# A message-passing kernel with its four engines' steps written out by hand: the order inside a step is changed

## The chip, the cores and the metric

The kernel runs on one core of a Trainium2 chip. The core has TensorE (matrix products into PSUM; its weight loads are a queue of their own, PEld in the rows), VectorE (DVE), ScalarE (ACT), GpSimd (POOL) and SyncE (SP), each with its own instruction stream; they meet only at semaphores. The metric is the device time of one execution in microseconds.

## The reference

A graph layer over 1250 nodes and 20000 edges, followed by a mixture-of-experts layer. The part that matters here is the one over the edges:

```python
edge_feat = jnp.concatenate([x[src], x[dst], edge_attr], axis=-1)   # 512 + 512 + 64
h = mish(edge_feat @ W1 + b1)                                       # 20000 x 512
messages = mish(h @ W2 + b2)                                        # 20000 x 512
agg = jax.ops.segment_sum(messages, dst, num_segments=x.shape[0])
u = mish(jnp.concatenate([x, agg], axis=-1) @ W3 + b3)
out = u @ W4 + b4
y = x + out
# layer norm of y, residual, and the expert layer: outside the change
```

mish(x) is x * tanh(softplus(x)).

## The kernel before, in words

The program has four stages: a prologue (the tables x @ W1 for source and destination rows, the split of weights, the places of the edges), the edge phase, the node phase and the expert layer. The change is in the edge phase alone (`edge_phase`, from line 610).

The edges are cut into 166 tiles of 128, taken two at a time: 83 pairs. Every pair goes through a pipeline that is longer than one step, so a step s works on several pairs at once. The names of the pairs in a step: p = s is in its first linear layer, r = s - 1 in the end of the first mish, g = s - 2 in the second linear layer, f = s - 3 in the end of the second mish, m = s - 4 in the sum over destinations, o = s - 5 in what is left of it, n = s + 1 is being prepared.

What a pair goes through:

- SP loads its indices and edge attributes (lines 681, 683).
- POOL gathers rows of the source table (line 698, two indirect transfers) and adds rows of the destination table onto them (line 705, two more, with an addition in the transfer), into one of three buffers.
- TensorE transposes the edge attributes (line 893), ScalarE copies them to `eaT` (line 745), VectorE subtracts the rounded half to get its low part (line 777). TensorE transposes the gathered rows in two halves of four (`gathered_bank`, line 832) and adds the products with the attribute weights (lines 866, 867).
- Mish is exp (line 729), min and + 1 (VectorE, line 809, "inc1"), square, ln, copy of `eaT` for the next pair, exp with -1 (lines 738, 740, 745, 748), and (a - 1) * x on VectorE (line 782, "h").
- h is split into a rounded part hTh (line 802) and the rest hTl (line 814), since the product with W2 is made of three: hTh W2h, hTh W2l (`hi_tile`) and hTl W2h (`lo_tile`), for each of the two tiles of the pair.
- The second mish is lines 735, 817 ("inc2"), 751, 754, 757 and 805 ("msg").
- msg is rounded to msg_hi (line 822). The rest, msg_lo, is taken for the pair's first tile by VectorE (line 797) and for its second by POOL (line 713). With a one-hot matrix of local destinations (lines 786, 791) TensorE sums the messages (lines 878, 879), and VectorE adds the two sums to `agg` (line 770). Which rows of `agg` these are is read from SBUF into a register of VectorE first (`value_load`, line 765).

PSUM is full: `ps_1` holds the first layer of two pairs and the sums share it, `ps_2` holds the second layer of two pairs. So TensorE's transposes of a pair wait until VectorE has added up the sums that were in the same half of `ps_1` (semaphore `summed`, line 859).

The order inside a step is the order of the code for each engine. There is no scheduler behind it: an engine that waits holds up all that stands behind it in its own stream.

Of the kernel before, what the change touches and what calls it, by code (L numbers as in the profile page):

```python
# [14 lines left out]
ALU = mybir.AluOpType  # L15
# [594 lines left out]
def edge_phase(nc, T):  # L610
# [8 lines left out]
    with ctx:  # L619
# [32 lines left out]

        FIRST, LAST = -5, PAIRS + 4

# [34 lines left out]
        def _(pool):  # L689
            for s in range(FIRST, LAST + 1):  # L690
                p = s + 2
                if exists(p):
# [4 lines left out]
                    for j in range(2):  # L697
                        pool.indirect_dma_start(out=gath[:, k, j, :], out_offset=None, in_=src_table[:, :],  # L698
                                                in_offset=bass.IndirectOffsetOnAxis(ap=idx_sl[:, p % IN, j, 0:1], axis=0)).then_inc(src_gath[k], 16)
                p = s + 1  # L700
                if exists(p):
                    k = p % GA
                    pool.wait_ge(*loaded(src_gath, GA, p, 32))
                    for j in range(2):
                        pool.indirect_dma_start(out=gath[:, k, j, :], out_offset=None, in_=dst_table[:, :],  # L705
                                                in_offset=bass.IndirectOffsetOnAxis(ap=idx_sl[:, p % IN, j, 1:2], axis=0),
                                                compute_op=ALU.add).then_inc(both_gath[k], 16)
                p = s - 4
                if exists(p):
# [9 lines left out]
        def _(act):  # L719
            nc.scalar.preload_act_table_set(EXP_LN_SET)  # L720

            for s in range(FIRST, LAST + 1):
                p, g, n = s, s - 2, s + 1
                a1, a2 = act1[:, p % 2], act2[:, g % A2]
                if exists(p):
# [15 lines left out]
                if exists(n):  # L741
                    act.wait_ge(S["eaT_ps"], n + 1)
                    if n >= 2:
                        act.wait_ge(S["lin1_ps"], n - 1)
                    nc.scalar.activation(eaT[:, n % 2, :], ps_1[:, n % 2, 0, :], ACT.Copy).then_inc(S["eaT_hi"], 1)
                if exists(p):
                    act.wait_ge(S["ln1"], p + 1)
                    nc.scalar.activation(a1, a1, ACT.Exp, scale=-1.0).then_inc(S["quot1"], 1)  # L748
                if exists(g):
                    act.wait_ge(S["inc2"], g + 1)  # L750
                    nc.scalar.activation(a2, a2, ACT.Square).then_inc(S["sq2"], 1)  # L751
                if exists(g):
                    act.wait_ge(S["sq2"], g + 1)
                    nc.scalar.activation(a2, a2, ACT.Ln, bias=half_col[:], scale=0.5).then_inc(S["ln2"], 1)  # L754
                if exists(g):
                    act.wait_ge(S["ln2"], g + 1)
                    nc.scalar.activation(a2, a2, ACT.Exp, scale=-1.0).then_inc(S["quot2"], 1)  # L757
                for w in act_parts.get(s, ()):
# [4 lines left out]
        def _(dve):  # L763
# [8 lines left out]
            for s in range(FIRST, LAST + 1):  # L772
                p, r, g, f, m, o, l = s, s - 1, s - 2, s - 3, s - 4, s - 5, s + 2
                a1, h, a2, a3, a4 = act1[:, p % 2], act1[:, r % 2], act2[:, g % A2], act2[:, f % A2], act2[:, m % A2]
                if exists(p):
                    dve.wait_ge(S["eaT_hi"], p + 1)
                    nc.vector.tensor_tensor(eaT[EDIM:, p % 2, :], ps_1[EDIM:, p % 2, 0, :], f32(eaT[EDIM:, p % 2, :]), ALU.subtract).then_inc(S["eaT_lo"], 1)
                if exists(o):
                    add_sums(o, 1)
                if exists(r):  # L780
# [6 lines left out]
                if exists(m):  # L787
                    dve.wait_ge(S["dst_ready"], m + 1)
                    if m >= 2:
                        dve.wait_ge(S["sum_ps"], m - 1)  # L790
                    nc.vector.tensor_tensor(onehot[:, m % 2], iota_n[:].unsqueeze(1).to_broadcast([P, 2, NE]),
                                            dloc[:, 2 * m:2 * m + 2].unsqueeze(2).to_broadcast([P, 2, NE]), ALU.is_equal).then_inc(S["onehot_ready"], 1)
                if exists(m):
                    dve.wait_ge(S["msg_hi_ready"], m + 1)
                    if m >= 2:
                        dve.wait_ge(S["sum_ps"], m - 1)
                    nc.vector.tensor_tensor(msg_lo[:, m % 2, 0], a4[:, 0], f32(msg_hi[:, m % 2, 0]), ALU.subtract).then_inc(S["msg_lo0_ready"], 1)
                if exists(r):
# [11 lines left out]
                if exists(m):  # L810
                    add_sums(m, 0)
                if exists(r):
                    dve.wait_ge(S["h_hi"], r + 1)
                    nc.vector.tensor_tensor(hTl[:, r % 2], h, f32(hTh[:, r % 2]), ALU.subtract).then_inc(S["h_lo"], 1)  # L814
                if exists(g):
                    dve.wait_ge(S["exp2"], g + 1)
                    nc.vector.tensor_scalar(a2, a2, EXP_MAX, 1.0, ALU.min, ALU.add).then_inc(S["inc2"], 1)  # L817
                if exists(f):
                    if f >= 2:
                        dve.wait_ge(S["sum_ps"], f - 1)  # L820
                    dve.wait_ge(S["msg_ready"], f + 1)
                    nc.vector.tensor_copy(msg_hi[:, f % 2], a3).then_inc(S["msg_hi_ready"], 1)  # L822
                for w in dve_parts.get(s, ()):
                    dve.wait_ge(S["w3_hi"], hi_order.index(w) + 1)
                    nc.vector.tensor_tensor(w3l[:, w, :], w_raw[:, w, :], f32(w3h[:, w, :]), ALU.subtract).then_inc(S["w3_lo"], 1)

        @block.tensor
        def _(pe):
# [21 lines left out]
            for s in range(FIRST, LAST + 1):  # L850
                p, n, r, g, m = s, s + 1, s - 1, s - 2, s - 4
                if exists(g):
                    hi_tile(g, 0)
                if exists(p):
                    pe.wait_ge(*loaded(both_gath, GA, p, 32))
                    pe.wait_ge(S["eaT_lo"], p + 1)
                    gathered_bank(p, 0)
                    if p >= 5:
                        pe.wait_ge(S["summed"], (p - 4) * 2)
                    gathered_bank(p, 1).then_inc(S["gath_read"], 1)  # L860
                if exists(g):
                    pe.wait_ge(S["h_lo"], g + 1)
                    lo_tile(g, 0)
                if exists(p):
# [21 lines left out]
                if exists(n):  # L886
# [886 lines left out]
```

## Time and profile before

| | us |
|---|---|
| median of 3 executions | 1303.34 (1301.61 to 1305.69) |
| profiled execution | 1305.69 |
| its span | 1304.1 |
| TensorE busy, share of the span | 1121.5 (86%) |
| VectorE busy | 986.5 (76%) |
| ScalarE busy | 875.0 (67%) |
| POOL busy | 734.9 (56%) |

Busy times say how full an engine is over the whole program; the edge phase lasts from about 140 to 920 us and is fuller than the mean. What matters in it is which wait ends last in a step, and that is read from the engines' instructions in order of time. A POOL instruction's duration contains time in which it waits for its turn. "Idle before" with "issue" behind it is time for which the profile shows no releaser.

### The profile page before, as it was taken

Reading aid. Unit: us, or ns where it says so; the run is one execution under the profiler, and the core shown is the slowest. Engines: PE = TensorE matmul, PEld = TensorE weight load, DVE = VectorE, ACT = ScalarE, POOL = GpSimd, SP = SyncE. Lnnn points to the kernel's source line nnn. Section 1 sums busy time; section 2 is a strip of 40 time slices with the busy share of each in tenths; the row PEclk is TensorE's granted clock in tenths of the full one; section 3 lists DMA queues with packets and bytes.
Section 4 is the critical chain, followed back from the end, with each engine's and each line's share of the span. In section 5 each row is a group of like instructions: output and inputs, shape, how many; then the busy total and the mean of one; then the engine's idle time right before and its main releaser. Section 6 shows DMA issues by size and latency. Waiting matters only on the chain. (4 is left out here: it accounts for less than half of the span.)

```text
span 1304.1 us, 21085 instructions
## 1 busy us (share of the span) xinstructions
PE 1121.5 (86%) x5823; PEld 912.0 (70%) x5824; DVE 986.5 (76%) x1793; ACT 875.0 (67%) x1061; POOL 734.9 (56%) x589
## 2 busy tenths in 40 slices
PE   0993699999999999999999999999479985679972
PEld 0762577888887888888888888888357764568851
DVE  2931389999999999999999999999737776643373
ACT  1310499999999999999999999999435441433340
POOL 1331677787877777777877778773211210744310
PEclk9997799999999999999999999999679995689965
DMA  5443766666666666676666666664010112634452
GB/s 149 161 164 87 154 131 127 127 127 129 126 126 127 126 130 126 128 128 128 126 129 127 130 126 126 126 123 105 16 50 26 46 48 90 193 106 115 126 188 84
DMA packets 137306, 153.49 MB, mean 118 GB/s; under 512 B 79293, under 2 KB 87884, under 8 KB 137129
## 3 DMA queue, kind: packets, MB, share of 16 engines
q0 software_dynamic: 40912, 101.69, 37.1%
q1 hardware_dynamic: 96281, 50.65, 14.8%
q8 instruction: 42, 0.69, 0.2%
q14 instruction: 55, 0.45, 0.1%
q10 hardware_dynamic: 16, 0.02, 0.0%
HBM read 141.73 MB, written 15.66 MB: 121 GB/s over the span
## 5 line engine op out<-in xcount | busy, mean ns | idle before, releaser
L698 POOL DMA_INDIRECT gath<-src_table,idx_sl x166 | 223.8, 1348 | 147.7 <-PE ps L832 86.5
L705 POOL DMA_INDIRECT gath<-dst_table,idx_sl x166 | 273.2, 1645 | 50.4 <-issue 50.4
L837 PE MATMUL ps<-W2h,hTh 128*128 128x512 f32 x664 | 263.0, 396 | 0.0
L837 PE MATMUL ps<-W2l,hTh 128*128 128x512 f32 x664 | 262.9, 396 | 0.0
L837 PE MATMUL ps<-W2h,hTl 128*128 128x512 f32 x664 | 188.5, 405 | 0.0
L713 POOL TENSOR_TENSOR msg_lo<-act,msg_hi 128x512 fp32r<-128x512 f32 x83 | 153.0, 1843 | 34.1 <-DVE msg_hi L822 34.1
L770 DVE TENSOR_TENSOR agg<-agg,ps 125x512 f32 x166 | 114.0, 687 | 58.2 <-issue 44.1
L837 PEld LDWEIGHTS ps<-W2l,hTh 128*128 128x128 f32 x664 | 125.1, 188 | 29.4
L837 PEld LDWEIGHTS ps<-W2h,hTh 128*128 128x128 f32 x664 | 125.5, 189 | 26.3
L729 ACT ACTIVATE act<-ps 128x1024 f32<-128x1024 f32 x83 | 85.2, 1027 | 72.8 <-issue 46.9
L832 PE MATMUL ps<-ident,gath 128*128 128x128 f32 x664 | 103.7, 282 | 29.0 <-DMA gath<-dst_table,idx_sl 14.9
L837 PEld LDWEIGHTS ps<-W2h,hTl 128*128 128x128 f32 x664 | 113.0, 189 | 15.5
L832 PEld LDWEIGHTS ps<-ident,gath 128*128 128x128 f32 x664 | 77.5, 142 | 58.3 <-DVE agg L770 26.6
L805 DVE SCALAR_TENSOR_TENSOR act<-act,ps 128x1024 f32<-128x1024 f32 x83 | 100.6, 1212 | 2.4 <-issue 1.3
L782 DVE SCALAR_TENSOR_TENSOR act<-act,ps 128x1024 f32<-128x1024 f32 x83 | 100.8, 1214 | 2.1 <-ACT act L748 2.1
L814 DVE TENSOR_TENSOR hTl<-act,hTh 128x1024 fp32r<-128x1024 f32 x83 | 101.0, 1217 | 0.0
L740 ACT ACTIVATE act<-act,half_col 128x1024 f32<-128x1024 f32 x83 | 95.8, 1154 | 2.7
L754 ACT ACTIVATE act<-act,half_col 128x1024 f32<-128x1024 f32 x83 | 95.6, 1152 | 2.7
L738 ACT ACTIVATE act<-act 128x1024 f32<-128x1024 f32 x83 | 88.1, 1062 | 3.8 <-DVE act L809 2.7
L757 ACT ACTIVATE act<-act 128x1024 f32<-128x1024 f32 x83 | 88.1, 1062 | 2.6
L751 ACT ACTIVATE act<-act 128x1024 f32<-128x1024 f32 x83 | 87.0, 1049 | 3.5 <-DVE act L817 3.5
L748 ACT ACTIVATE act<-act 128x1024 f32<-128x1024 f32 x83 | 87.4, 1054 | 0.0
(315 smaller groups left out, 2580.7 us busy)
## 6 DMA issues: line engine op xcount, KB each, us to landing
f_w_raw<-in_L_ffn_w_dram SPq DMA_DIRECT2D x32, 512.0 KB, 4.7
ea_sl<-ea_scr SPq DMA_DIRECT2D x332, 32.0 KB
ea_scr<-in_edge_attr_dram POOLq DMA_DIRECT2D x1, 5000.0 KB
w_raw<-in_L_gnn_W_dram SPq DMA_DIRECT2D x3, 1024.0 KB, 18.7
idx_sl<-idx_scr SPq DMA_DIRECT2D x166, 1.5 KB
gath<-src_table,idx_sl POOLq DMA_INDIRECT x166
gath<-dst_table,idx_sl POOLq DMA_INDIRECT x166
x_raw<-in_x_dram SPq DMA_DIRECT2D x5, 500.0 KB
```

Of the source, the lines that this page charges most:

```text
L698: pool.indirect_dma_start(out=gath[:, k, j, :], out_offset=None, in_=src_table[:, :], in_offset=bass.IndirectOffsetOnAxis(ap=idx_sl[:, p % ...
L705: pool.indirect_dma_start(out=gath[:, k, j, :], out_offset=None, in_=dst_table[:, :], in_offset=bass.IndirectOffsetOnAxis(ap=idx_sl[:, p % ...
L713: nc.gpsimd.tensor_tensor(msg_lo[:, p % 2, 1], act2[:, p % A2, 1], f32(msg_hi[:, p % 2, 1]), ALU.subtract).then_inc(S["msg_lo1_ready"], 1)
L738: nc.scalar.activation(a1, a1, ACT.Square).then_inc(S["sq1"], 1)
L740: nc.scalar.activation(a1, a1, ACT.Ln, bias=half_col[:], scale=0.5).then_inc(S["ln1"], 1)
L754: nc.scalar.activation(a2, a2, ACT.Ln, bias=half_col[:], scale=0.5).then_inc(S["ln2"], 1)
L770: nc.vector.tensor_tensor(row, row, sums(p)[0:NB, j, :], ALU.add).then_inc(S["summed"], 1)
L782: nc.vector.scalar_tensor_tensor(out=h, in0=h, scalar=1.0, in1=ps_1[:, r % 2], op0=ALU.subtract, op1=ALU.mult).then_inc(S["h_ready"], 1)
L805: nc.vector.scalar_tensor_tensor(out=a3, in0=a3, scalar=1.0, in1=ps_2[:, f % 2], op0=ALU.subtract, op1=ALU.mult).then_inc(S["msg_ready"], 1)
L814: nc.vector.tensor_tensor(hTl[:, r % 2], h, f32(hTh[:, r % 2]), ALU.subtract).then_inc(S["h_lo"], 1)
L832: ins = nc.tensor.matmul(ps_1[:, p % 2, d, j * P:(j + 1) * P], lhsT=gath[:, p % GA, j, d * P:(d + 1) * P], rhs=ident[:], is_transpose=True ...
L837: return nc.tensor.matmul(ps_2[:, p % 2, j, :], part[:, p % 2, d, j * P:(j + 1) * P], weights[:, d, :], start=False, stop=last)
```

## The change

The streams of POOL, ScalarE, VectorE and TensorE get another order in the edge phase, and the borders of a step are drawn elsewhere. The diff, cut to the parts that are moved:

```diff
-        FIRST, LAST = -5, PAIRS + 4
+        FIRST, LAST = -5, PAIRS + 3
...
         def _(pool):
             for s in range(FIRST, LAST + 1):
-                p = s + 2
+                p = s + 1
+                if exists(p):
...
+                        pool.indirect_dma_start(out=gath[:, k, j, :], out_offset=None, in_=dst_table[:, :],
...
+                p = s + 3
                 if exists(p):
...
-                p = s + 1
-                if exists(p):
...
-                        pool.indirect_dma_start(out=gath[:, k, j, :], out_offset=None, in_=dst_table[:, :],
...
-                p = s - 4
+                p = s - 3
                 if exists(p):
                     pool.wait_ge(S["msg_hi_ready"], p + 1)
...
+                if exists(f):
+                    act.wait_ge(S["ln2"], f + 1)
+                    nc.scalar.activation(a3, a3, ACT.Exp, scale=-1.0).then_inc(S["quot2"], 1)
...
+                if exists(g):
+                    act.wait_ge(S["inc2"], g + 1)
+                    nc.scalar.activation(a2, a2, ACT.Square).then_inc(S["sq2"], 1)
                 if exists(p):
                     act.wait_ge(S["ln1"], p + 1)
                     nc.scalar.activation(a1, a1, ACT.Exp, scale=-1.0).then_inc(S["quot1"], 1)
                 if exists(g):
-                    act.wait_ge(S["inc2"], g + 1)
-                    nc.scalar.activation(a2, a2, ACT.Square).then_inc(S["sq2"], 1)
...
-                if exists(r):
-                    dve.wait_ge(S["h_hi"], r + 1)
-                    nc.vector.tensor_tensor(hTl[:, r % 2], h, f32(hTh[:, r % 2]), ALU.subtract).then_inc(S["h_lo"], 1)
-                if exists(g):
-                    dve.wait_ge(S["exp2"], g + 1)
-                    nc.vector.tensor_scalar(a2, a2, EXP_MAX, 1.0, ALU.min, ALU.add).then_inc(S["inc2"], 1)
                 if exists(f):
...
                     nc.vector.tensor_copy(msg_hi[:, f % 2], a3).then_inc(S["msg_hi_ready"], 1)
+                if exists(g):
+                    dve.wait_ge(S["exp2"], g + 1)
+                    nc.vector.tensor_scalar(a2, a2, EXP_MAX, 1.0, ALU.min, ALU.add).then_inc(S["inc2"], 1)
+                if exists(r):
+                    dve.wait_ge(S["h_hi"], r + 1)
+                    nc.vector.tensor_tensor(hTl[:, r % 2], h, f32(hTh[:, r % 2]), ALU.subtract).then_inc(S["h_lo"], 1)
+                if exists(n):
+                    dve.wait_ge(S["eaT_hi"], n + 1)
+                    nc.vector.tensor_tensor(eaT[EDIM:, n % 2, :], ps_1[EDIM:, n % 2, 0, :], f32(eaT[EDIM:, n % 2, :]), ALU.subtract).then_inc(S["eaT_lo"], 1)
+                if exists(m):
+                    add_sums(m, 1)
+                if exists(f):
+                    dve.wait_ge(S["msg_hi_ready"], f + 1)
+                    nc.vector.tensor_tensor(msg_lo[:, f % 2, 0], a3[:, 0], f32(msg_hi[:, f % 2, 0]), ALU.subtract).then_inc(S["msg_lo0_ready"], 1)
...
                 if exists(g):
                     pe.wait_ge(S["h_lo"], g + 1)
-                    lo_tile(g, 0)
+                    lo_tile(g, 1)
...
                 if exists(g):
-                    lo_tile(g, 1).then_inc(S["lin2_ps"], 1)
+                    lo_tile(g, 0).then_inc(S["lin2_ps"], 1)
...
+                if exists(r):
+                    hi_tile(r, 0)
+                if exists(n):
+                    pe.wait_ge(*loaded(both_gath, GA, n, 32))
+                    pe.wait_ge(S["eaT_lo"], n + 1)
+                    gathered_bank(n, 0)
```

`hi_tile(g, 0)`, the first half of the gathered transposes and VectorE's subtraction for `eaT` stood at the head of the next step before and stand at the end of this one now, which leaves them at the same place of the cycle.

VectorE from the first sum of a step on, in the middle of the edge phase. `act` is the buffer of either mish, `agg` the running sums; line 814 is hTl, 817 inc2, 822 msg_hi, 777 the low part of eaT. Before:

```order
L770 TENSOR_TENSOR agg<-agg,ps 125x512
L814 TENSOR_TENSOR hTl<-act,hTh 128x1024
L817 TENSOR_SCALAR act<-act 128x1024
L822 CAST msg_hi<-act 128x1024
L777 TENSOR_TENSOR eaT<-ps,eaT 64x256
L765 TENSOR_LOAD block_i
L765 ISA x2
L770 ISA
L770 TENSOR_TENSOR agg<-agg,ps 125x512
L782 SCALAR_TENSOR_TENSOR act<-act,ps 128x1024
L786 TENSOR_TENSOR dloc<-idx_sl,block_off 128x2
L791 TENSOR_TENSOR onehot<-iota_n,dloc 128x252
```

And now (line 806 is msg_hi, 809 inc2, 812 hTl, 815 eaT, 820 VectorE's part of msg_lo, 779 onehot, 783 h):

```order
L770 TENSOR_TENSOR agg<-agg,ps 125x512
L806 CAST msg_hi<-act 128x1024
L809 TENSOR_SCALAR act<-act 128x1024
L812 TENSOR_TENSOR hTl<-act,hTh 128x1024
L815 TENSOR_TENSOR eaT<-ps,eaT 64x256
L765 TENSOR_LOAD block_i
L765 ISA x2
L770 ISA
L770 TENSOR_TENSOR agg<-agg,ps 125x512
L820 TENSOR_TENSOR msg_lo<-act,msg_hi 128x512
L779 TENSOR_TENSOR onehot<-iota_n,dloc 128x252
L783 SCALAR_TENSOR_TENSOR act<-act,ps 128x1024
```

msg_hi has moved from the end of this half to its head, with inc2 and hTl behind it; after the second sum h comes behind the low part of msg and the one-hot matrix.

POOL at the same place, before:

```order
L698 DMA gath<-src_table,idx_sl 128x512 x2
L705 DMA gath<-dst_table,idx_sl 128x512 x2
L713 TENSOR_TENSOR msg_lo<-act,msg_hi 128x512
L698 DMA gath<-src_table,idx_sl 128x512 x2
L705 DMA gath<-dst_table,idx_sl 128x512 x2
```

And now (696 is the gather from the destination table, 706 the one from the source table):

```order
L706 DMA gath<-src_table,idx_sl 128x512 x2
L713 TENSOR_TENSOR msg_lo<-act,msg_hi 128x512
L696 DMA gath<-dst_table,idx_sl 128x512 x2
L706 DMA gath<-src_table,idx_sl 128x512 x2
L713 TENSOR_TENSOR msg_lo<-act,msg_hi 128x512
```

The subtraction of line 713 stood behind the gathers from the destination table and stands ahead of them now, behind those from the source table.

## Rows read from the trace of the kernel before

**Rows 1.** Busy times in a stretch: start:end, length, PE, PEld, DVE, ACT, POOL, PEclk, DMA share, GB/s.

```profile
400.00:500.00 100.00, 98.68 (x512) 80.45 (x511) 91.72 (x139) 92.08 (x98) 79.50 (x54) 1.00 0.65 128
```

**Rows 2.** Timeline of ACT: start, us, engine, line, op, out<-in, count [idle before]; steps 5 and 81.

```profile
173.84 1.03 ACT L729 ACTIVATE act<-ps 128x1024 f32<-128x1024 f32 x1
...
887.01 1.03 ACT L729 ACTIVATE act<-ps 128x1024 f32<-128x1024 f32 x1 [0.97 <-PE ps L867]
```

**Rows 3.** Timeline of ACT, one undisturbed step.

```profile
511.60 1.03 ACT L729 ACTIVATE act<-ps 128x1024 f32<-128x1024 f32 x1 [0.64 <-issue]
...
515.77 0.39 ACT L745 ACTIVATE eaT<-ps 128x256 fp32r<-128x256 f32 x1
...
520.97 1.03 ACT L729 ACTIVATE act<-ps 128x1024 f32<-128x1024 f32 x1 [0.65 <-issue]
```

**Rows 4.** Timeline of PEld in that step; waits of PEld, 300 to 900: total, times, longest.

```profile
518.39 0.42 PEld L832 LDWEIGHTS ps<-ident,gath 128*128 128x128 f32 x4 [0.37 <-DVE agg L770]
...
PEld ps L832 <- DVE agg L770: 21.8, 59, 0.7
```

**Rows 5.** Timeline of ACT, the last two steps.

```profile
896.03 1.02 ACT L729 ACTIVATE act<-ps 128x1024 f32<-128x1024 f32 x1 [0.29 <-PE ps L867]
...
905.07 1.03 ACT L729 ACTIVATE act<-ps 128x1024 f32<-128x1024 f32 x1 [0.29 <-PE ps L867]
```

**Rows 6.** Timeline of DVE in the step of rows 3.

```profile
513.57 0.69 DVE L770 TENSOR_TENSOR agg<-agg,ps 125x512 f32 x1
514.17 1.22 DVE L814 TENSOR_TENSOR hTl<-act,hTh 128x1024 fp32r<-128x1024 f32 x1
515.31 0.69 DVE L817 TENSOR_SCALAR act<-act 128x1024 f32<-128x1024 f32 x1
515.91 0.68 DVE L822 CAST msg_hi<-act 128x1024 fp32r<-128x1024 f32 x1
516.62 0.43 DVE L777 TENSOR_TENSOR eaT<-ps,eaT 64x256 fp32r<-64x256 f32 x1
517.65 0.69 DVE L770 TENSOR_TENSOR agg<-agg,ps 125x512 f32 x1 [0.60 <-issue]
...
519.79 0.68 DVE L797 TENSOR_TENSOR msg_lo<-act,msg_hi 128x512 fp32r<-128x512 f32 x1
...
522.12 0.68 DVE L809 TENSOR_SCALAR act<-act 128x1024 f32<-128x1024 f32 x1
```

**Rows 7.** Line 765, register loads: count, ns min/median/max, first and last start.

```profile
L765 DVEq TENSOR_LOAD <-block_i x1: 947/947/947, 516.2 to 516.2; - x1
...
L765 DVEq TENSOR_LOAD <-block_i x1: 300/300/300, 891.6 to 891.6; - x1
```

**Rows 8.** Timeline of POOL, from a dst gather of that step to the next.

```profile
515.73 1.68 POOL L705 DMA_INDIRECT gath<-dst_table,idx_sl  x1 [0.30 <-issue]
...
519.85 1.49 POOL L698 DMA_INDIRECT gath<-src_table,idx_sl  x1 [1.11 <-PE ps L832]
...
525.10 1.70 POOL L705 DMA_INDIRECT gath<-dst_table,idx_sl  x1 [0.30 <-issue]
526.25 1.87 POOL L713 TENSOR_TENSOR msg_lo<-act,msg_hi 128x512 fp32r<-128x512 f32 x1
```

**Rows 9.** Timelines of DVE and POOL where both read SBUF.

```profile
631.43 1.08 DVE L786 TENSOR_TENSOR dloc<-idx_sl,block_off 128x2 f32<-128x2 int32 x1
...
924.68 2.35 DVE L825 TENSOR_TENSOR w1l_w3l<-w_raw,w1h_w3h 128x512 fp32r<-128x512 f32 x2
...
924.84 1.64 POOL L713 TENSOR_TENSOR msg_lo<-act,msg_hi 128x512 fp32r<-128x512 f32 x1 [2.50 <-DVE msg_hi L822]
```

**Rows 10.** The same in the prologue.

```profile
42.30 4.11 POOL L341 COPY xn_op<-xn_all 125x512 f32<-125x512 f32 x2 [1.00 <-issue]
...
43.12 2.81 DVE L430 TENSOR_SCALAR xn_all<-x_raw,mv,rs 125x512 f32<-125x512 f32 x6
...
46.43 1.27 DVE L461 TENSOR_SCALAR below<-dst_i 125x160 f32<-125x160 int32 x4
```

More of the change, by code:

```diff
@@ L690, in _ @@
             for s in range(FIRST, LAST + 1):
-                p = s + 2
+                p = s + 1
+                if exists(p):
+                    k = p % GA
+                    pool.wait_ge(*loaded(src_gath, GA, p, 32))
+                    for j in range(2):
+                        pool.indirect_dma_start(out=gath[:, k, j, :], out_offset=None, in_=dst_table[:, :],
+                                                in_offset=bass.IndirectOffsetOnAxis(ap=idx_sl[:, p % IN, j, 1:2], axis=0),
+                                                compute_op=ALU.add).then_inc(both_gath[k], 16)
+                p = s + 3
                 if exists(p):
@@ L699, in _ @@
                                                 in_offset=bass.IndirectOffsetOnAxis(ap=idx_sl[:, p % IN, j, 0:1], axis=0)).then_inc(src_gath[k], 16)
-                p = s + 1
-                if exists(p):
-                    k = p % GA
-                    pool.wait_ge(*loaded(src_gath, GA, p, 32))
-                    for j in range(2):
-                        pool.indirect_dma_start(out=gath[:, k, j, :], out_offset=None, in_=dst_table[:, :],
-                                                in_offset=bass.IndirectOffsetOnAxis(ap=idx_sl[:, p % IN, j, 1:2], axis=0),
-                                                compute_op=ALU.add).then_inc(both_gath[k], 16)
-                p = s - 4
+                p = s - 3
                 if exists(p):
@@ L722, in _ @@
             for s in range(FIRST, LAST + 1):
-                p, g, n = s, s - 2, s + 1
-                a1, a2 = act1[:, p % 2], act2[:, g % A2]
+                p, g, f, n = s, s - 2, s - 3, s + 1
+                a1, a2, a3 = act1[:, p % 2], act2[:, g % A2], act2[:, f % A2]
+                if exists(f):
+                    act.wait_ge(S["ln2"], f + 1)
+                    nc.scalar.activation(a3, a3, ACT.Exp, scale=-1.0).then_inc(S["quot2"], 1)
                 if exists(p):
@@ L749, in _ @@
                 if exists(g):
-                    act.wait_ge(S["inc2"], g + 1)
-                    nc.scalar.activation(a2, a2, ACT.Square).then_inc(S["sq2"], 1)
-                if exists(g):
                     act.wait_ge(S["sq2"], g + 1)
                     nc.scalar.activation(a2, a2, ACT.Ln, bias=half_col[:], scale=0.5).then_inc(S["ln2"], 1)
-                if exists(g):
-                    act.wait_ge(S["ln2"], g + 1)
-                    nc.scalar.activation(a2, a2, ACT.Exp, scale=-1.0).then_inc(S["quot2"], 1)
                 for w in act_parts.get(s, ()):
@@ L772, in _ @@
             for s in range(FIRST, LAST + 1):
[L773 to L779, printed above, removed]
+                p, r, g, f, m, n, l = s, s - 1, s - 2, s - 3, s - 4, s + 1, s + 2
+                a1, h, a2, a3 = act1[:, p % 2], act1[:, r % 2], act2[:, g % A2], act2[:, f % A2]
+                if exists(m):
+                    dve.wait_ge(S["dst_ready"], m + 1)
+                    if m >= 2:
+                        dve.wait_ge(S["sum_ps"], m - 1)
+                    nc.vector.tensor_tensor(onehot[:, m % 2], iota_n[:].unsqueeze(1).to_broadcast([P, 2, NE]),
+                                            dloc[:, 2 * m:2 * m + 2].unsqueeze(2).to_broadcast([P, 2, NE]), ALU.is_equal).then_inc(S["onehot_ready"], 1)
                 if exists(r):
@@ L786, in _ @@
                     nc.vector.tensor_tensor(dloc[:, 2 * l:2 * l + 2], idx_sl[:, l % IN, :, 2], block_off[:, 2 * l:2 * l + 2], ALU.subtract).then_inc(S["dst_ready"], 1)
[L787 to L797, printed above, removed]
                 if exists(r):
@@ L811, in _ @@
                     add_sums(m, 0)
-                if exists(r):
-                    dve.wait_ge(S["h_hi"], r + 1)
-                    nc.vector.tensor_tensor(hTl[:, r % 2], h, f32(hTh[:, r % 2]), ALU.subtract).then_inc(S["h_lo"], 1)
-                if exists(g):
-                    dve.wait_ge(S["exp2"], g + 1)
-                    nc.vector.tensor_scalar(a2, a2, EXP_MAX, 1.0, ALU.min, ALU.add).then_inc(S["inc2"], 1)
                 if exists(f):
@@ L822, in _ @@
                     nc.vector.tensor_copy(msg_hi[:, f % 2], a3).then_inc(S["msg_hi_ready"], 1)
+                if exists(g):
[7 more added lines that the diff above has]
+                    nc.vector.tensor_tensor(eaT[EDIM:, n % 2, :], ps_1[EDIM:, n % 2, 0, :], f32(eaT[EDIM:, n % 2, :]), ALU.subtract).then_inc(S["eaT_lo"], 1)
+                if exists(m):
+                    add_sums(m, 1)
+                if exists(f):
+                    dve.wait_ge(S["msg_hi_ready"], f + 1)
+                    nc.vector.tensor_tensor(msg_lo[:, f % 2, 0], a3[:, 0], f32(msg_hi[:, f % 2, 0]), ALU.subtract).then_inc(S["msg_lo0_ready"], 1)
                 for w in dve_parts.get(s, ()):
@@ L851, in _ @@
                 p, n, r, g, m = s, s + 1, s - 1, s - 2, s - 4
-                if exists(g):
-                    hi_tile(g, 0)
                 if exists(p):
-                    pe.wait_ge(*loaded(both_gath, GA, p, 32))
-                    pe.wait_ge(S["eaT_lo"], p + 1)
-                    gathered_bank(p, 0)
                     if p >= 5:
```

## The prediction

> **What bounds the kernel now.** I read the page first, then one stretch of the edge phase by engine, the waits in it, and one step of every engine in order of time. In the edge phase TensorE is busy 98.7 of 100 us at a granted clock of 1.00 (2.4 GHz) [rows 1]. From the fifth exponential of line 729 to the 81st, 76 steps take 887.01 - 173.84 = 713.2 us [rows 2], 9.38 us a step, and an undisturbed step takes 520.97 - 511.60 = 9.37 [rows 3]. So the 83 pairs are over half of the kernel, and the change is worth what it does to one step, times 76.
>
> TensorE is not quite the bound. Its weight loads for the second half of the gathered transposes wait 0.37 us for VectorE's second sum (line 770) in the step shown, and 59 times between 300 and 900 us [rows 4]. What it does without that wait is in the trace too: in the last steps the exponentials follow each other at 905.07 - 896.03 = 9.04 [rows 5].
>
> The chain that closes a step starts at E = 511.60, the exponential of line 729: three more functions and the copy of line 745 (to 516.16) [rows 3], then on VectorE the small subtraction of line 777, the register load of line 765 with its register work, the second sum at 517.65 [rows 6], on TensorE the weight load at 518.39 [rows 4], and 2.58 us of matmuls to the next E at 520.97. The register load took 0.947 us there and 0.300 at 891.6 [rows 7]; that is why the sum comes late. VectorE runs without a hole except 0.60 us ahead of that sum [rows 6]. POOL has 1.11 us to spare in a step, in its wait for the transposes [rows 8].
>
> **The change part by part.** Nothing is added or taken away in a step: the same instructions stand in another order, and many of the edits only draw the step's border elsewhere. TensorE's cycle stays, except that the two low tiles change places (four matmuls each, same operands and sizes): nothing. ScalarE swaps the square of pair g with the last exponential of pair p. Both are about 1 us, their inputs are there in time, and ScalarE waits 0.65 us for TensorE in any case [rows 3]: nothing. The loop ends one step earlier; that step held only the last sum: nothing.
>
> On VectorE the second half of a step was, by start: sum 513.57, hTl 514.17, inc2 515.31, msg_hi 515.91, eaT 516.62 [rows 6]. Now it is sum, msg_hi, inc2, hTl, eaT. With the distances of those rows (0.60 for the sum, inc2 and msg_hi, 1.14 for hTl) and E as zero: sum at 1.97, msg_hi at 2.57, inc2 at 3.17, hTl at 3.77, eaT at 4.91, where it was 5.02. The half after the second sum keeps its content (522.12 - 517.65 = 4.47); hTh now stands only behind dloc and waits for h to end, for which I take 0.07. Taken alone, VectorE loses nothing, and the step would stay near 9.4 or fall.
>
> But POOL's line 713 moves too. Before, POOL issued two src gathers and two dst gathers, then the subtraction msg_lo, which fell beside eaT, the sum and h on VectorE; these read PSUM. Now the subtraction stands ahead of the dst gathers. POOL reaches it about 1.13 after the second src gather (526.25 - 525.10 is that distance for a dst gather [rows 8]), at E + 1.8, or E + 2.3 where the dst gathers push it back, and waits for msg_hi, whose end is at 2.57 + 0.68 = 3.25. So it is released right behind msg_hi, and beside it on VectorE run inc2 and hTl, from SBUF to SBUF.
>
> What such a meeting costs, the trace shows in the tail. At 924.84 the same POOL subtraction is released 0.08 after msg_hi's end, and VectorE follows with two subtractions of line 825, each with two SBUF inputs [rows 9]. Alone one has 0.68 and the next starts 0.60 after it (line 797 has the same shape [rows 6]), 1.28 for two; here the pair takes 2.35. POOL waited out the first, ended at 924.84 + 1.64 = 926.48, and held the second back by 2.35 - 1.28 = 1.07 us. And dloc, two columns wide, takes 1.08 at 631.43 behind a running msg_lo [rows 9].
>
> The Trainium skill (SBUF — State Buffer, section Who interferes with whom) has a rule for this: a VectorE instruction with two SBUF inputs contends with a GpSimd instruction that reads SBUF, a cast or tensor_scalar in its two-port mode contends too, and the order of issue decides who blocks. The trace agrees with the first part by the 1.07. By the last part POOL, issued ahead of hTl, gets the port first, which is the sum below; were DMA descriptors the only thing that VectorE could disturb, it would be 9.04.
>
> The sum: POOL's subtraction starts at 3.25 + 0.08, waits out inc2 and ends 1.64 later, at 4.97. hTl (its pair in the tail ended 927.03, 0.55 after POOL, 0.13 less than the 0.68 it has alone) ends at 4.97 + 1.22 - 0.13 = 6.06. eaT starts 0.08 before that, at 5.98. The second sum starts 0.35 after eaT, at 6.33; the register load, which follows the ScalarE copy at 4.56, is through by 4.56 + 0.95 + 0.55 = 6.06, so it no longer counts. The sum takes 0.69, TensorE follows in 0.05 and needs 2.58 to the next E: 9.65. The step goes from 9.37 to 9.65. The bounds are 9.04 (no collision) and 9.37 + 1.07 = 10.44 (none of the blocked time hidden); of the 1.07, 0.11 comes back by the earlier eaT and the rest by the late load, whose place the blocked time takes. I take the collision, because its row is the same POOL instruction released by the same VectorE instruction. 76 x 0.28 = +21 us.
>
> POOL's own content is 9.37 - 1.11 = 8.26 us a step, over a us below 9.65, and the dst gathers, now issued from about E + 5.1 to E + 8.7, land long before the transposes that need them (a step later, at + 6.4). No cost while that us is there. VectorE's own round is 7.83 from the first sum to the next inc1, 1.07 and 0.60: 9.50, just below.
>
> Against the profiled execution's 1305.69 (span 1304.1) this gives 1327. That run is the highest of the three, 2.35 over the median of 1303.34; against the median it is 1303.3 + 21 = 1324.
>
> **Rivals.** First: VectorE keeps its port from inc2 to hTl, and POOL's subtraction runs behind hTl, beside eaT and the sum. For it: at 43.12 six VectorE instructions of line 430 run back to back in 2.81 us, while the second of two POOL copies waits among them (4.11 us for the two). Against it: at 46.43 four small ones of line 461, 160 columns each, take 1.27, 0.32 each against 0.47 for the 512 columns of the six, so something gets in between them [rows 10]. Then eaT is at 4.91, the register load is quick if no dst gather is being issued at that time (the 0.947 one fell into 515.73 to 517.41, the second dst gather; now the subtraction is there), the sum starts by 5.50 and ends by 6.2, ahead of the 6.4 at which TensorE comes to its second half. TensorE is the bound at 9.04: -0.33 x 76 = -25 us, 1278. Chance 0.24. It decides as soon as hTl's mean stays under 1.3 us.
>
> Second: no change. The collision is shorter and takes just the hole: 9.37, 1303. Chance 0.06.
>
> Third: the step's first register load gets slow as well, because the dst gathers now end closer to it. The first sum is then 0.63 later, with the collision on top: 10.3, +70, 1373. For it: the 0.947 [rows 7]. Against it: the last dst gather has been issued 2 us before that load. Chance 0.08.
>
> **How the numbers follow.** Forecast 0.62, rivals 0.24, 0.06, 0.08. The likeliest's own range is 1314 (step 9.51, VectorE's own round) to 1335 (9.79, if POOL begins 0.1 later than in the tail). The range given takes in the first rival and leaves out the third: 1275 to 1335. About 0.3% (4 us) is what a measurement tells from no change. Faster: 0.25. Same: 0.08. Slower: 0.67.
>
> **What would show it.** hTl (now line 812) with a mean near 2.3 us instead of 1.22, POOL's msg_lo released by msg_hi in nearly all steps, eaT near E + 6.0, no hole on VectorE ahead of the second sum, exponentials 9.65 apart, and TensorE's first transposes waiting for eaT. The forecast is wrong if hTl keeps 1.22 (the first rival); its mechanism is wrong if the step gets longer while hTl does not.

## The result, and the profile after

The changed kernel takes 1353.75 us (median, 1352.32 to 1354.95) against 1303.32 for the kernel before beside it: a ratio of 1.0385, 95% interval 1.0366 to 1.0405. It is slower by 50 us, where 21 were forecast and 1335 was the top of the range. The profiled execution took 1354.71 us (span 1352.9), 49.0 more than the one before.

The fifth and the 81st exponential (line 732 now) come first, then one step on ScalarE and the last two exponentials, to be laid beside [rows 2, 3, 5]:

```profile
175.10 1.03 ACT L732 ACTIVATE act<-ps 128x1024 f32<-128x1024 f32 x1 [0.43 <-PE ps L860]
...
504.00 1.03 ACT L732 ACTIVATE act<-ps 128x1024 f32<-128x1024 f32 x1 [1.41 <-PE ps L860]
...
514.00 1.03 ACT L732 ACTIVATE act<-ps 128x1024 f32<-128x1024 f32 x1 [1.41 <-PE ps L860]
...
933.16 1.03 ACT L732 ACTIVATE act<-ps 128x1024 f32<-128x1024 f32 x1 [1.34 <-PE ps L860]
943.06 1.02 ACT L732 ACTIVATE act<-ps 128x1024 f32<-128x1024 f32 x1 [1.32 <-PE ps L860]
952.97 1.03 ACT L732 ACTIVATE act<-ps 128x1024 f32<-128x1024 f32 x1 [1.31 <-PE ps L860]
```

The 76 steps take 933.16 - 175.10 = 758.1 us, 9.97 each, where they took 713.2 [rows 2]. That is 44.9 of the 49.0. The last two steps take 9.90 and 9.91 where they took 9.02 and 9.04 [rows 2, 5], which is 1.7 more, and the fifth exponential is 1.3 later; that last part is chance, since among the experiments below, which leave the prologue as it is, it lies anywhere from 171.6 to 175.0. The other 1.1 are not followed up here.

VectorE in that step (start, us, line, operation), to be laid beside [rows 6]:

```profile
505.28 0.68 DVE L799 TENSOR_SCALAR act<-act 128x1024 f32<-128x1024 f32 x1
506.07 0.69 DVE L770 TENSOR_TENSOR agg<-agg,ps 125x512 f32 x1
506.68 0.69 DVE L806 CAST msg_hi<-act 128x1024 fp32r<-128x1024 f32 x1
507.28 0.69 DVE L809 TENSOR_SCALAR act<-act 128x1024 f32<-128x1024 f32 x1
507.88 2.31 DVE L812 TENSOR_TENSOR hTl<-act,hTh 128x1024 fp32r<-128x1024 f32 x1
510.23 0.43 DVE L815 TENSOR_TENSOR eaT<-ps,eaT 64x256 fp32r<-64x256 f32 x1
510.68 0.69 DVE L770 TENSOR_TENSOR agg<-agg,ps 125x512 f32 x1
511.29 0.68 DVE L820 TENSOR_TENSOR msg_lo<-act,msg_hi 128x512 fp32r<-128x512 f32 x1
```

POOL beside it, to be laid beside [rows 8]:

```profile
504.05 1.04 POOL L706 DMA_INDIRECT gath<-src_table,idx_sl  x1 [0.30 <-issue]
505.40 1.41 POOL L706 DMA_INDIRECT gath<-src_table,idx_sl  x1 [0.30 <-issue]
507.44 1.67 POOL L713 TENSOR_TENSOR msg_lo<-act,msg_hi 128x512 fp32r<-128x512 f32 x1 [0.63 <-DVE msg_hi L806]
```

hTl takes 2.31 where it took 1.22 [rows 6]. POOL is released 0.07 after msg_hi's end (507.37), is at its subtraction until 509.11, and hTl ends 1.08 later, at 510.19. In [rows 6] the hole of 0.60 stood in front of the second sum; here nothing does. The waits of 300 to 900 us (total, times, longest) say who passes the delay on:

```profile
ACT act L732 <- PE ps L860: 83.7, 60, 1.7
PEld ps L830 <- issue: 56.8, 60, 1.2
POOL msg_lo L713 <- DVE msg_hi L806: 37.5, 60, 0.9
...
PE ps L830 <- DVE eaT L815: 32.4, 60, 0.8
...
PEld ps L830 <- DVE agg L770: 14.3, 60, 0.2
DVE agg L770 <- issue: 2.6, 10, 0.4
```

TensorE's first half of the gathered transposes waits for eaT in every step, its second half for the sum, and ScalarE waits 1.4 us a step for TensorE. From 400 to 500 us VectorE is busy 98.6 and TensorE 94.8, where it was 91.7 and 98.7 [rows 1]:

```profile
400.00:500.00 100.00, 94.78 (x483) 74.92 (x482) 98.63 (x131) 85.52 (x91) 83.23 (x51) 1.00 0.61 119
```

The granted clock is 1.00 in this stretch in both; it plays no part.

### The profile page after: what moved, and what is told of

It reads as the page before. It is cut to its first block and busy times, and to the rows that moved or that the text cites. A ratio compares the mean times of both kernels' runs of the same rounds, so it can differ in the third digit from the quotient of the medians.

```text
span 1352.9 us, 21004 instructions
## 1 busy us (share of the span) xinstructions
PE 1134.4 (84%) x5823; PEld 903.5 (67%) x5824; DVE 1081.9 (80%) x1793; ACT 868.1 (64%) x1061; POOL 807.4 (60%) x589
## 5 line engine op out<-in xcount | busy, mean ns | idle before, releaser
L696 POOL DMA_INDIRECT gath<-dst_table,idx_sl x166 | 340.3, 2050 | 38.5 <-issue 31.7
L706 POOL DMA_INDIRECT gath<-src_table,idx_sl x166 | 200.3, 1207 | 88.8 <-issue 48.8
L812 DVE TENSOR_TENSOR hTl<-act,hTh 128x1024 fp32r<-128x1024 f32 x83 | 190.0, 2289 | 0.0
L713 POOL TENSOR_TENSOR msg_lo<-act,msg_hi 128x512 fp32r<-128x512 f32 x83 | 138.2, 1665 | 83.7 <-DVE msg_hi L806 83.7
L830 PE MATMUL ps<-ident,gath 128*128 128x128 f32 x664 | 107.2, 286 | 60.7 <-DVE eaT L815 46.4
L830 PEld LDWEIGHTS ps<-ident,gath 128*128 128x128 f32 x664 | 71.0, 142 | 112.3 <-issue 79.1
```

Source lines behind the costliest of these rows:

```text
L713: nc.gpsimd.tensor_tensor(msg_lo[:, p % 2, 1], act2[:, p % A2, 1], f32(msg_hi[:, p % 2, 1]), ALU.subtract).then_inc(S["msg_lo1_ready"], 1)
L830: ins = nc.tensor.matmul(ps_1[:, p % 2, d, j * P:(j + 1) * P], lhsT=gath[:, p % GA, j, d * P:(d + 1) * P], rhs=ident[:], is_transpose=True ...
```

## The experiments

Theory 1: POOL's subtraction, now released behind msg_hi and under way when hTl is due, holds hTl back by 1.1 us ("the meeting" below), and all of the loss is this and what follows it. The rivals: the new order on VectorE costs by itself, or POOL's new order does. "Step" below is the distance from the fifth exponential to the 81st by 76, from each trace: 9.38 for the kernel before, 9.97 for the changed one. Each ratio is to the kernel before on the same chip.

### Taking the meeting away, in three ways

**POOL's subtraction waits for hTl** (`e1_after_wait_hTl`).

```diff
                     pool.wait_ge(S["msg_hi_ready"], p + 1)
+                    pool.wait_ge(S["h_lo"], min(p + 3, PAIRS))
```

> The changed kernel with one more wait: POOL's subtraction msg_lo also waits for hTl, so that it starts behind it, beside eaT and the second sum, which read PSUM. Theory 1 (POOL's subtraction holds the SBUF read that hTl needs): hTl falls from 2.31 to 1.22 us, the step from 9.97 to 9.04-9.15, total 1278 to 1288; VectorE's own msg_lo (line 820) may wait up to 0.3 us behind POOL. Rival (the new order on VectorE costs by itself, by the first half of the step being later): hTl 1.22, but the step stays above 9.7, total 1335 or more. Rival 2 (POOL's new order makes the gathers late): total 1353 or more, with waits on transfers.

Measured: 1279.86, ratio 0.9831 (0.9812 to 0.9850), step 9.04. Two exponentials of it, each again released by TensorE:

```profile
499.38 1.03 ACT L733 ACTIVATE act<-ps 128x1024 f32<-128x1024 f32 x1 [0.34 <-PE ps L861]
508.39 1.03 ACT L733 ACTIVATE act<-ps 128x1024 f32<-128x1024 f32 x1 [0.42 <-PE ps L861]
```

**POOL's subtraction shrinks to 2 columns from the third pair on** (`e5_after_pool_2_columns`). It leaves out the low part of the other 510 columns of each pair's second tile; in its place the sum takes what the first two pairs left in the buffer.

```diff
-  nc.gpsimd.tensor_tensor(msg_lo[:, p % 2, 1], act2[:, p % A2, 1], ...
+  c = HID if p < 2 else 2
+  nc.gpsimd.tensor_tensor(msg_lo[:, p % 2, 1, 0:c], act2[:, p % A2, 1, 0:c], ...
```

> The changed kernel with POOL's subtraction cut to 2 of 512 columns from the third pair on; the low part of the messages of each pair's second tile is left out for the other columns. Theory 1: hTl falls from 2.31 to under 1.4 us, the step to 9.04-9.15, total 1278 to 1288. Rival (the order on VectorE costs, or POOL's order of gathers): hTl falls, but the total stays above 1335.

Measured: 1281.31, ratio 0.9843 (0.9823 to 0.9863), step 9.06.

**VectorE's msg_hi goes back behind hTl** (`e7_after_msg_hi_behind_hTl`): the block of line 806 moved behind that of line 812, POOL as changed.

> The changed kernel with VectorE's msg_hi put back behind hTl and inc2, as it stood before; POOL's stream stays as changed, so its subtraction is released later, beside eaT and the second sum, which read PSUM. Theory 1: hTl back at 1.22 us, VectorE's own low part of msg behind the second sum 0.2 us longer than its 0.68, the step at TensorE's 9.04 to 9.1, the time 1278 to 1290. Rival (POOL's new order costs by itself, whatever it meets, as its gathers come later): above 1300.

Measured: 1278.99, ratio 0.9813 (0.9788 to 0.9838), step 9.04.

The groups of VectorE between 300 and 900 us (count, busy us, mean ns). hTl in the changed kernel, then in the first of the three, with VectorE's own low part of msg below it:

```profile
L812 DVE TENSOR_TENSOR hTl<-act,hTh 128x1024 fp32r<-128x1024 f32 x61 | 141.3, 2316 | 0.0
```

```profile
L813 DVE TENSOR_TENSOR hTl<-act,hTh 128x1024 fp32r<-128x1024 f32 x66 | 79.6, 1206 | 0.0
L821 DVE TENSOR_TENSOR msg_lo<-act,msg_hi 128x512 fp32r<-128x512 f32 x67 | 60.5, 903 | 0.0
```

hTl is back at 1.2 us in all three (1206, 1217, 1219 ns), and not only the 50 us are gone but 21 to 24 more: the changed order without the meeting leaves TensorE as the bound, at the 9.04 of [rows 5]. What is left of the meeting falls on VectorE's msg_lo (903 ns instead of 684 in the first, 1034 in the third) and is hidden. VectorE's new order by itself costs nothing beside POOL's new one.

### The two orders taken apart

**The kernel before with POOL's new order** (`e2_before_pool_after`): POOL's block alone is that of the changed kernel.

> The kernel before with only POOL's stream of the changed one (subtraction ahead of the dst gathers). Theory 1: msg_hi is followed by eaT, the sum and h, which read PSUM, so nothing collides and hTl keeps 1.22. If the register load of line 765 is slow only where a transfer with addition begins (these move by half a step), it falls from 0.95 to 0.30 us, the hole of 0.60 ahead of the second sum goes, and the step is 9.04 to 9.15: total 1278 to 1288. If the load is slow for another cause: 1303. Rival (POOL's order itself costs): 1340 or more.

Measured: 1278.93, ratio 0.9815 (0.9798 to 0.9831), step 9.04; hTl 1217 ns. The register loads between 300 and 900 us (ns min/median/max), none of them slow now:

```profile
L765 DVEq TENSOR_LOAD <-block_i x134: 299/303/320, 301.2 to 897.3; - x134
```

**The changed kernel with POOL's old order** (`e3_after_pool_before`).

> The changed kernel with POOL's stream of the kernel before: two src gathers, two dst gathers, and the subtraction of line 713 last, a pair later. Theory 1 (what costs is an overlap with VectorE instructions that read SBUF): hTl is back at 1.22 us; POOL's subtraction now runs at E + 5.3 to E + 7.1 and meets VectorE's own low part of msg behind the second sum, which gets longer than its 0.68, and a register load is slow again where a dst transfer starts; the step is about 9.6 and the time 1303 to 1330. Rival (the order on VectorE alone costs the 50 us): the time stays at 1353. Rival 2 (VectorE's new order is harmless with any stream of POOL that spares hTl): TensorE is the bound, 1280.

Measured: 1304.73, ratio 0.9992 (0.9976 to 1.0009), step 9.31, inside the time that theory 1 gave but a step 0.3 below its 9.6. hTl has a mean of 1283 ns: 1.2 us but for 4 of the 64 steps, where it takes 2.3 to 2.6. Two others are longer than in the changed kernel (684 and 700 ns):

```profile
L820 DVE TENSOR_TENSOR msg_lo<-act,msg_hi 128x512 fp32r<-128x512 f32 x64 | 63.7, 995 | 0.0
L806 DVE CAST msg_hi<-act 128x1024 fp32r<-128x1024 f32 x64 | 55.7, 871 | 0.0
```

Together they add some 0.5 us to a step in which VectorE hardly has a hole (98.4 of 100 us busy from 400 to 500), so here VectorE's own round, 9.24 us from one first sum to the next (500.94 to 510.18), stands above TensorE's 9.04. That VectorE is the bound is read from the trace; no run took the two away.

So each half is harmless alone: POOL's half even gains 1.9%, since it moves the dst gathers away from the register load of [rows 7], and VectorE's half is worth nothing beside POOL's old order. Only the two together put POOL's subtraction beside hTl in every step.

### The register load that held the kernel before

**The kernel before with both loads of a pair ahead of inc1** (`e4_before_loads_early`).

```diff
+                if exists(m):
+                    load_rows(m)          # both value_load of line 765
                 if exists(p):
                     dve.wait_ge(...)      # inc1, line 809
```

> The kernel before with both register loads of a pair issued between msg (line 805) and inc1, while VectorE works on msg. Theory 1 on what bound the kernel before: the late second load. Then the second sum follows eaT at once (hole 0.60 gone), the step is 9.04 to 9.10 and the total 1278 to 1283. Rival (VectorE or the sum itself is the bound, the load was only hidden idle time): total 1300 to 1306.

Measured: 1277.47, ratio 0.9809 (0.9791 to 0.9828), step 9.03. It confirms the reading of the kernel before: without the 0.60 in front of the second sum [rows 6] TensorE is the bound. The sum (line 776 here) follows eaT (line 783) 0.03 after its end:

```profile
503.01 0.43 DVE L783 TENSOR_TENSOR eaT<-ps,eaT 64x256 fp32r<-64x256 f32 x1
503.47 0.69 DVE L776 TENSOR_TENSOR agg<-agg,ps 125x512 f32 x1
```

**Both of these gains together** (`e11_before_pool_after_loads_early`): POOL's new order and the early loads.

> The kernel before with both of the edits that each brought it to about 1278 alone: POOL's stream of the changed kernel, and both register loads ahead of inc1. If each only removed the wait in front of TensorE, whose own work takes 9.04 a step, the two together give nothing more than one: 1275 to 1279. If they remove different waits, the time falls below 1272.

Measured: 1309.31, ratio 1.0047 (1.0032 to 1.0062), step 9.43. I had expected 1275 to 1279 and missed. inc1 now waits for the loads in every step: VectorE, POOL and the two register loads (count, ns min/median/max, start) in one step:

```profile
510.37 1.22 DVE L811 SCALAR_TENSOR_TENSOR act<-act,ps 128x1024 f32<-128x1024 f32 x1
512.33 0.69 DVE L817 TENSOR_SCALAR act<-act 128x1024 f32<-128x1024 f32 x1 [0.75 <-issue]
...
509.92 1.95 POOL L696 DMA_INDIRECT gath<-dst_table,idx_sl  x1 [0.30 <-issue]
...
L768 DVEq TENSOR_LOAD <-block_i x1: 1062/1062/1062, 510.3 to 510.3; - x1
...
L768 DVEq TENSOR_LOAD <-block_i x1: 299/299/299, 511.7 to 511.7; - x1
```

The first load starts 0.4 after POOL began to issue the second dst gather and takes 1.06; the load of [rows 7] started 0.47 after such an issue [rows 8] and took 0.947. Two more cases lie in between. With POOL's old order in the changed kernel (`e3_after_pool_before`) the distance is 0.8:

```profile
502.82 1.63 POOL L705 DMA_INDIRECT gath<-dst_table,idx_sl  x1 [0.30 <-issue]
...
L765 DVEq TENSOR_LOAD <-block_i x1: 612/612/612, 503.6 to 503.6; - x1
```

and where POOL waits for hTl (`e1_after_wait_hTl`) it is 1.35:

```profile
508.15 2.26 POOL L696 DMA_INDIRECT gath<-dst_table,idx_sl  x1 [0.30 <-issue]
...
L766 DVEq TENSOR_LOAD <-block_i x1: 302/302/302, 509.5 to 509.5; - x1
```

The three slow loads end about 1.4 us after the issue began (a load's start is given to 0.1 us); the last, which starts near that point, takes 0.30 although POOL is still at it. That fits a hold in the early part of POOL's issue and not over the whole of it. It is no full account: the first load of a step in the changed kernel takes 0.33 to 0.73 (median 0.37) though it starts some 3.1 after the last dst gather began, between two src gathers. Which resource holds a load, no run here shows.

### Who is held back

**The changed kernel with hTl directly behind msg_hi, inc2 behind hTl** (`e9_after_hTl_first`).

> The changed kernel, with hTl directly behind msg_hi and inc2 behind hTl; msg_hi still releases POOL's subtraction at the same place. Theory 1 (POOL waits out the VectorE instruction under way when it is released, then holds back the next one that reads SBUF, of whatever kind): hTl keeps 1.22 us, inc2 gets longer by the same 1.1 us, 0.68 to about 1.8, eaT ends up where it was, and the time stays at 1345 to 1355. Rival (only an instruction with two SBUF inputs is held back; inc2 has one): inc2 keeps 0.68, POOL runs beside it, TensorE is the bound, 1280.

Measured: 1365.74, ratio 1.0476 (1.0451 to 1.0501), step 10.09. VectorE, with line 809 now hTl and 812 inc2, then POOL, ScalarE and its wait:

```profile
508.33 0.69 DVE L806 CAST msg_hi<-act 128x1024 fp32r<-128x1024 f32 x1
508.94 1.22 DVE L809 TENSOR_TENSOR hTl<-act,hTh 128x1024 fp32r<-128x1024 f32 x1
510.07 1.78 DVE L812 TENSOR_SCALAR act<-act 128x1024 f32<-128x1024 f32 x1
511.88 0.43 DVE L815 TENSOR_TENSOR eaT<-ps,eaT 64x256 fp32r<-64x256 f32 x1
...
509.10 2.19 POOL L713 TENSOR_TENSOR msg_lo<-act,msg_hi 128x512 fp32r<-128x512 f32 x1 [1.15 <-DVE msg_hi L806]
...
511.88 1.06 ACT L751 ACTIVATE act<-act 128x1024 f32<-128x1024 f32 x1 [1.52 <-DVE act L812]
...
515.93 1.01 ACT L732 ACTIVATE act<-ps 128x1024 f32<-128x1024 f32 x1
...
ACT act L751 <- DVE act L812: 92.4, 60, 1.9
```

POOL waits out hTl, which is under way when it is released (2.19 us instead of 1.67), and then holds back the next instruction, inc2, by 1.10 us: 1.78 instead of 0.68, with a single SBUF input. So the 1.1 us falls on the SBUF-to-SBUF instruction that comes second, on either of the two kinds tried here. The Trainium skill (SBUF — State Buffer, section Who interferes with whom) has both halves: tensor_scalar in a two-port mode contends as an instruction with two SBUF inputs does, and what was issued first goes first; the trace agrees with both, by the 1.10 and the 2.19. The time came out 12 us above the changed kernel, not level with it: inc2 feeds ScalarE's square (line 751), which waits 92.4 us between 300 and 900 (last row), and the exponential of line 732 is the fourth function behind it and starts without a wait of its own. So here the same 1.1 us costs more on an instruction that another engine waits for.

### The terms that the sum had too small

In three of these four the low part of the edge attributes goes into a buffer that nothing reads. `eaT` keeps the rounded attributes in its upper half as well, so the product takes them twice and leaves the low part out; TensorE's instructions stay the same.

**The small subtraction over all 128 partitions, into a buffer of its own** (`e6_after_eaT_128_partitions`), **the same on the upper 64** (`e12_after_eaT_64_own_buffer`), **the loads ahead of inc1** (`e8_after_loads_early`), **and the first and third together** (`e10_after_both`).

```diff
-  tensor_tensor(eaT[EDIM:, n % 2, :], ps_1[EDIM:, n % 2, 0, :], f32(eaT[EDIM:, n % 2, :]), ALU.subtract)
+  tensor_tensor(ea_lo[:, n % 2, :], ps_1[:, n % 2, 0, :], f32(eaT[:, n % 2, :]), ALU.subtract)           # 128
+  tensor_tensor(ea_lo[EDIM:, n % 2, :], ps_1[EDIM:, n % 2, 0, :], f32(eaT[EDIM:, n % 2, :]), ALU.subtract) # 64
```

> The changed kernel, with VectorE's small subtraction of line 815 made over all 128 partitions and into a buffer of its own, in place of the upper 64 partitions of eaT (the low part of the edge attributes is left out of the product). It tests the first mis-sized term. Theory 1: the instruction on 64 partitions starts only after hTl has ended and the second sum only after it has ended; on 128 partitions it starts some 0.08 to 0.1 ahead of hTl's end and the sum some 0.35 after it, so a step is about 0.2 us shorter, 9.75 to 9.8 in place of 9.97, and the time is 1336 to 1340. Rival: the spacing comes from the operand in PSUM or from the wait on ScalarE's copy; then the starts stay at E + 6.23 and E + 6.68 and the time stays at 1353.

> The changed kernel, with the small subtraction of line 815 still on the upper 64 partitions, but written into a buffer of its own (the low part of the edge attributes is left out of the product). It separates two things that the run on 128 partitions changed together: the partitions and the buffer. If the half set of partitions makes its neighbours wait, the starts stay at E + 6.16 for it and E + 6.62 for the second sum (medians of the changed kernel), the step at 9.93 and the time at 1353. If writing in place over its own second input does it, they come to E + 6.1 and E + 6.4 and the time to 1338, as on 128 partitions.

> The changed kernel, with both register loads of a pair's sums issued ahead of inc1, so that neither stands directly in front of a sum. It tests the second mis-sized term. Theory 1: the first sum, which starts at E + 2.07 and up to E + 2.4 in the changed kernel, starts at about E + 1.9; hTl stays at 2.3 us since the meeting with POOL stays; the step falls by 0.1 to 0.2 to about 9.8, and the time is 1337 to 1344. Rival 1: the first sum is held by TensorE, not by its load: no change, 1353. Rival 2, that the loads alone made the step long: hTl falls to 1.22 and the time to 1280.

> The changed kernel with both edits together: the small subtraction of eaT over 128 partitions into a buffer of its own (the low part of the edge attributes is left out) and both register loads ahead of inc1. If the two terms are what the forecast's sum had too small, and nothing else is missing, the step comes to the 9.65 that was forecast, 9.55 to 9.7, and the time to 1320 to 1330. If it stays above 1335, a third term is missing; if it falls to 1280, the meeting of POOL and hTl is not what makes the step long.

Measured, with starts after the exponential (medians over 65 steps of each trace):

| | us | ratio, interval | step | first sum | hTl | small subtraction | second sum |
|---|---|---|---|---|---|---|---|
| forecast | 1324 | | 9.65 | 1.97 | 3.77 | 5.98 | 6.33 |
| changed kernel | 1353.75 | 1.0385 (1.0366, 1.0405) | 9.97 | 1.98 | 3.81 | 6.16 | 6.62 |
| 128 partitions | 1338.12 | 1.0252 (1.0230, 1.0274) | 9.79 | 2.05 | 3.86 | 6.11 | 6.44 |
| 64, own buffer | 1352.35 | 1.0373 (1.0346, 1.0400) | 9.99 | 1.99 | 3.81 | 6.16 | 6.62 |
| loads early | 1350.15 | 1.0341 (1.0324, 1.0358) | 9.94 | 1.98 | 3.81 | 6.15 | 6.61 |
| 128 and loads | 1331.34 | 1.0194 (1.0175, 1.0212) | 9.71 | 1.98 | 3.81 | 6.06 | 6.39 |

One step on VectorE with both edits, then with the 64 partitions in a buffer of their own (lines 821 and 813 are hTl, 777 and 771 the sum):

```profile
506.54 2.32 DVE L821 TENSOR_TENSOR hTl<-act,hTh 128x1024 fp32r<-128x1024 f32 x1
508.78 0.41 DVE L824 TENSOR_TENSOR ea_lo<-ps,eaT 128x256 fp32r<-128x256 f32 x1
509.12 0.67 DVE L777 TENSOR_TENSOR agg<-agg,ps 125x512 f32 x1
```

```profile
506.72 2.32 DVE L813 TENSOR_TENSOR hTl<-act,hTh 128x1024 fp32r<-128x1024 f32 x1
509.07 0.43 DVE L816 TENSOR_TENSOR ea_lo<-ps,eaT 64x256 fp32r<-64x256 f32 x1
509.53 0.69 DVE L771 TENSOR_TENSOR agg<-agg,ps 125x512 f32 x1
```

On 128 partitions the subtraction starts 0.08 before hTl ends (508.86) and the sum 0.07 before its end. On the upper 64 each starts 0.03 after the end of the one ahead (509.04 and 509.50). The buffer makes no difference, the partitions do: 0.11 at the start of the small subtraction and 0.12 at the start of the sum, 0.23 a step. The run on 128 alone gains 0.20 of that in its median step (9.73), as its first sum comes 0.07 later. The PSUM operand and the wait for ScalarE's copy are the same in all of them, so they are not the cause; whether it is the number of partitions or the one on which they start, these runs do not separate. The early loads alone give 0.03 of the mean step and nothing of the median (9.93 in both), so that expectation missed: the first sum stays at 1.98 without a load in front of it. That fits its first rival: TensorE's last product of line 872 ends 1.83 us after the exponential (505.44 + 0.39 - 504.00 in the changed kernel) and the sum needs it.

```profile
505.44 0.39 PE L872 MATMUL ps<-msg_lo,onehot 128*126 128x512 f32 x1
```

Both edits together bring the step to 9.71 (median 9.69) and the time to 1331, each just above what I had set for them (9.70 and 1330): the forecast's sum was short by these terms and by little else.

## Why the prediction was wrong, point by point

- **What bounds the kernel before: right.** Taking the register load out of the way gave 9.03 a step, TensorE's own time, as [rows 5] said. The five fastest runs, made by five different edits, all stop at 9.03 to 9.06.
- **TensorE, ScalarE, the borders of the step at nothing: right.** With the meeting gone the changed order runs at 9.04.
- **The meeting: right, in place and nearly in size.** POOL is released by msg_hi, waits out inc2, and hTl takes 2.32 (median) where 2.29 was taken (6.06 - 3.77). It starts at 3.81, 0.04 late, so it ends 0.07 late, at 6.13. The rows of the tail [rows 9] and no others gave this.
- **"eaT starts 0.08 before that, at 5.98": wrong, and the main miss.** It starts 0.03 after hTl's end: 6.16.
- **"The second sum starts 0.35 after eaT": wrong by the same cause.** It is 0.46: 0.43 and 0.03. These two make 0.22 of the 0.28 by which the median step (9.93) exceeds 9.65; hTl's 0.07 is the rest. It could have been read: in [rows 6] msg_hi ends at 515.91 + 0.68 = 516.59 and the small subtraction starts at 516.62, while hTl, inc2 and msg_hi each start some 0.08 before their predecessor's end. I took that spacing for an instruction on which it does not hold. The Trainium skill (VectorE: DVE Perf Modes, section Two Vector instructions with no wait between them) says that an instruction whose input starts in another group of 32 partitions than the last one read from that memory starts only when all earlier ones have finished; that holds for the small subtraction, and again for the sum behind it, and the two runs above agree with it, on 64 partitions and on 128.
- **"The register load no longer counts": right for the second** (305 ns beside 947 in [rows 7]). The first takes 0.37 (median) and moves the sum in some steps. Most of the 0.04 between the median step of 9.93 and the mean of 9.97 is that, as the early loads took 0.03 of it away.
- **POOL's own content, 8.26 a step: wrong, and without effect.** POOL waits 0.63 us a step for msg_hi (37.5 over 60 steps) and for hardly anything else, so its content is 9.97 - 0.63 = 9.3. The gathers from the destination table take 2.08 us (mean) instead of 1.65, and its subtraction 1.67. The us that was to be spare was 0.63, which was still enough.
- **What the miss is made of.** The 76 steps cost 44.9 us where 21 were forecast, 24 of the nearly 30 us; the last two steps, which I had left out of the sum, pay 0.87 each, 1.7; the later start is 1.3. What is left is the 1.1 named above and the spread between executions.
- **The likeliest case's own range** (9.51 to 9.79) allowed at its upper end only for POOL's start, not for the spacings on VectorE, on which the starts of eaT and of the second sum rested.
- **The rivals.** The first would have been the case had POOL lost the port: hTl is back at 1.22 only where I took the meeting away or put another instruction in its place. The third (first load slow, 10.3) did not occur; its load gained 0.05 us, not 0.63. No change was excluded by the doubled hTl.

A version better than both kernels is there in four forms: the kernel before with early loads (0.9809), the kernel before with POOL's new order (0.9815), the changed kernel with msg_hi put back (0.9813), and the changed kernel with POOL waiting for hTl (0.9831). They cannot be told from each other, and all stand at TensorE's 9.04, so for more, TensorE's own work has to become less.

## What to carry to other kernels

Two streams that were each reordered well can still be bad together: for every instruction of POOL that reads SBUF, write down which VectorE instructions will run while it does (this one takes 1.30 us where nothing holds it, in `e1_after_wait_hTl`), and put ones there that read PSUM or stand off the critical path. Read spacings between instructions from the same instruction in the trace, not from its neighbours, above all where it works on another range of partitions. And a gain that removes a wait in front of a bound is not added to another that removes the same wait; it can instead bring back a wait at the new place, as the early loads did under POOL's new order.

## What the runs showed of the hardware that I had not expected

- A register load of VectorE takes 0.30 us, but 0.61, 0.95 and 1.06 when it starts 0.8, 0.47 and 0.4 us after POOL has begun to issue its second gather with addition; started 1.35 us after, it takes 0.30 again. In the changed kernel the first load of a step takes 0.33 to 0.73 without such a gather; its cause is open.
- A 64-partition instruction on the upper half starts 0.11 us later, and its successor another 0.12, against the same instruction on 128 partitions.
- A POOL subtraction of 512 columns that is released while VectorE works from SBUF to SBUF waits that instruction out and then costs the next one, also from SBUF to SBUF, 1.10 us, with one SBUF input (1.78 for 0.68) as with two (2.32 for 1.22).
